# Row sums and end sums by reductions on VectorE, terms on GpSimd, and w1 split in place

### Which function is being tuned?

```python
# h: depthwise 3x3 conv (pad 1) + bias, then 8x8 mean pool: (128, 64, 64, 128) -> (128, 64, 128)
h = conv_and_pool(x, conv_w, conv_b)
h = concatenate([cls_tok broadcast, h], axis=1)              # 65 tokens of 128
a = layernorm(h)
# mixer: xs = a @ W_proj (4 of them), filters f = pe @ W_filt (3 of them), causal
y = xs[0]
for i in range(3):
    y = irfft(rfft(y) * rfft(f[i])) * xs[i + 1]              # along the tokens, padded to twice
h = h + y
b = layernorm(h)
# ffn: 8 experts of 128 x 512 x 128, all computed, the best two mixed by confidence
xn = layer_norm(b, ln_g, ln_b)
top_p, top_i = top_k(softmax(xn @ Wg), 2)
o[e] = gelu(xn @ W1[e] + b1[e]) @ W2[e] + b2[e]
combined = sum over the two of o[top_i] * top_p / sum(top_p)
out = h + layer_norm(b + combined, out_g, out_b)
```

### What was edited?

- The sums over a window's row are one tensor_reduce per row on VectorE (8 a tile, 1,024 values in, 128 out). The sum of the eight row sums and the sums of the two end columns are two further reductions (1,024 and 2,048 values in). The results go to small tiles of their own, and x is not written.
- GpSimd does no adds on x. It multiplies corners, edge rows, ends and total with the coefficients, four instructions a tile.
- The raw w1 has the bytes of its own low part (w1_lo), the split is done in place, and each expert's split waits for group 0's product with it. All loads of x follow in the order of tiles; a tile's load waits for the reductions and the corner terms of the tile three before.
- In the mixer, the imaginary products stay in PSUM, and the two sums read one operand there. The last y stays in PSUM, and h1 reads it there, one addition for each tile.
- Some small tiles share bytes (ident is one of the shift matrices, xhat is half of prod), with the waits for that. The scheduler's graph follows all this, so the order of work changes on every engine.

```diff
--- before.py
+++ after.py
-STAGE_TILE, STAGE_ROW = 2, POOL // 2
-ROW_PLAN = ((1, 3), (2, 4), (1, 5), (1, 2), (1, 6))
-ROW_AFTER = {2: (0,), 3: (1, 2), 4: (3,)}
-ROW_ADDS = len(ROW_PLAN)
-EDGE_STEPS, MID_STEPS = 8, 8
-EDGE_SCALED = 6
...
-POOL_ROWS = frozenset({(0, 0), (1, 1), (1, 2), (1, 4), (2, 2), (3, 2), (3, 3), (4, 1), (4, 3), (4, 4), (5, 0), (5, 1), (5, 3), (6, 3), (7, 1), (7, 4)})
...
+            for r in LOAD_ORDER:
+                put("DVE", 1150, w, "rows", t, r, [("load_x", t, r), ("edge_terms", t - 1, 0) if t else None])
+            put("POOL", 1400, w, "corner_terms", t, 0,
+                [("load_x", t, 0), ("load_x", t, POOL - 1), ("coef_copy", 0, 0), ("conv", t - 2, 0) if t > 1 else None])
+            put("POOL", 900, w, "edge_terms", t, 0,
+                [("rows", t, 0), ("rows", t, POOL - 1), ("coef_copy", 0, 0), ("conv", t - 2, 0) if t > 1 else None])
+            put("DVE", 2230, w, "ends", t, 0, [("rows", t, LOAD_ORDER[-1]), ("end_terms", t - 1, 0) if t else None])
+            put("DVE", 1150, w, "total", t, 0, [("rows", t, LOAD_ORDER[-1]), ("mid_terms", t - 1, 0) if t else None])
+            put("POOL", 900, w, "end_terms", t, 0,
+                [("ends", t, 0), ("coef_copy", 0, 0), ("conv", t - 2, 1) if t > 1 else None])
+            put("POOL", 460, w, "mid_terms", t, 0,
+                [("total", t, 0), ("coef_copy", 0, 0), ("conv", t - 2, 1) if t > 1 else None])
+            put("PE", 1500, w, "conv", t, 0, [("corner_terms", t, 0), ("edge_terms", t, 0), ("mats", 0, 0), old("pool", g - 1)])
+            put("PE", 750, w, "conv", t, 1, [("end_terms", t, 0), ("mid_terms", t, 0)])
...
-                put("DVE", 1600, w, "products", g, (k, t), [("dft", g, (k, t))])
+                put("DVE", 1400, w, "products", g, (k, t), [("dft", g, (k, t)), None if k else old("xhat_T", g - 1)])
...
-                put("POOL", 1225, 5, "split_lo", 0, e, [("split_hi", 0, e)])
+                put("POOL", 1350, 5, "split_lo", 0, e, [("split_hi", 0, e), ("ffn1", 0, (e, PAIRS - 1))])
...
-        ident = sb("ident_sb", [P, P])
+        mats = sb("mats", [P, 3, 3, P])
+        ident = mats[:, ALL, ALL, :]
...
         w1_hi = sb("w1_hi", [P, NE, HID], F32R)
+        with nc.sbuf_tensor("w1_raw", [P, NE, HID], F32) as w1_raw:
+            pass
         w1_lo = sb("w1_lo", [P, NE, HID], F32R)
...
-        w1_stage = xb[:, STAGE_TILE, STAGE_ROW:POOL, :].rearrange("p r n -> p (r n)")\
-            .rearrange("p (e h) -> p e h", e=NE)
...
+        row_total = sb("row_total", [P, POOL, CH])
+        alls = sb("alls", [P, 3, CH])
...
-        prod = sb("prod", [P, 4, TG, CH])
-
-        cls_part, cls_sum, cls_xhat = prod[:, 0:STAGES, 0, :], prod[:, STAGES, 0, :], prod[:, 0, 1, :]
+        prod = sb("prod", [P, 2, TG, CH])
...
-        xhat = sb("xhat", [P, TG, CH])
+        xhat = prod[:, 0]
...
-            def load_rows(t, rows):
+            def load_tile(t):
                 row = x.rearrange("b (i r) (j w) c -> b i r j (w c)", r=POOL, w=POOL)
                 if t >= XBUFS:
 
-                    eng.wait_ge(S["mid_steps"], MID_STEPS * (t - XBUFS + 1))
-                for r in rows:
+                    eng.wait_ge(S["rows_totalled"], POOL * (t - XBUFS + 1))
+                    eng.wait_ge(S["ends_totalled"], t - XBUFS + 1)
+                    eng.wait_ge(S["corner_terms_ready"], t - XBUFS + 1)
+                for r in LOAD_ORDER:
                     eng.dma_start(xb[:, t % XBUFS, r, :],
                                   row[t * IMG:(t + 1) * IMG, :, r].rearrange("b i j c -> (b i) j c"))\
                         .then_inc(x_row[t % XBUFS][r], XROW)
 
-            load_rows(0, LOAD_ORDER)
+            load_tile(0)
 
             for e in range(NE):
-                eng.dma_start(w1_stage[:, e, :], w1[:, e, :]).then_inc(w1_loaded[e], 16)
+                eng.dma_start(w1_raw[:, e, :], w1[:, e, :]).then_inc(w1_loaded[e], 16)
                 eng.dma_start(w2s[:, e, :, :], w2[:, e, :, :]).then_inc(w2_loaded[e], 16)
             for dst, src in out_w:
                 eng.dma_start(dst, src).then_inc(S["out_w_loaded"], 16)
-            load_rows(1, LOAD_ORDER)
-            load_rows(STAGE_TILE, [r for r in LOAD_ORDER if r < STAGE_ROW])
-
-            eng.wait_ge(S["ffn1_done"], PAIRS * NE)
-            eng.wait_ge(S["w1_hi_ready"], NE)
-            eng.wait_ge(S["w1_lo_ready"], NE)
-            load_rows(STAGE_TILE, [r for r in LOAD_ORDER if r >= STAGE_ROW])
-            for t in range(STAGE_TILE + 1, TILES):
-                load_rows(t, LOAD_ORDER)
+            for t in range(1, TILES):
+                load_tile(t)
 
             eng.wait_ge(S["cls_out_steps"], CLS_OUT + 16)
             eng.wait_ge(S["out_stored"], 16 * IMG * NG)
 
...
+        def waits_x(eng, t, r):
+            eng.wait_ge(x_row[t % XBUFS][r], XROW * (t // XBUFS + 1))
...
                 if stage == "split_lo":
                     eng.wait_ge(S["w1_hi_ready"], k + 1)
-                    eng.tensor_tensor(w1_lo[:, k, :], w1_stage[:, k, :], w1_hi[:, k, :].bitcast(F32), ALU.subtract)\
+                    eng.wait_ge(S["ffn1_done"], PAIRS * (k + 1))
+                    eng.tensor_tensor(w1_lo[:, k, :], w1_raw[:, k, :], w1_hi[:, k, :].bitcast(F32), ALU.subtract)\
                         .then_inc(S["w1_lo_ready"], 1)
-                if stage == "rows":
-                    add_rows(eng, g, k)
-                if stage == "edge":
-                    edge(eng, g, k)
+                if stage == "corner_terms":
+                    t = g
+                    if t == 0:
+                        eng.wait_ge(S["coef_ready"], 1)
+                    waits_x(eng, t, 0)
+                    waits_x(eng, t, POOL - 1)
+                    wait(eng, S["conv_edge_done"], t - 1)
+                    eng.tensor_tensor(terms[:, t % 2, EDGES, EDGES, :], cols[:, t % XBUFS, 0:POOL:POOL - 1, 0:POOL:POOL - 1, :],
+                                      coef[:, EDGES, EDGES, :], ALU.mult).then_inc(S["corner_terms_ready"], 1)
+                if stage == "edge_terms":
+                    t = g
+                    eng.wait_ge(S["rows_totalled"], POOL * t + 2)
+                    if t == 0:
+                        eng.wait_ge(S["coef_ready"], 1)
+                    wait(eng, S["conv_edge_done"], t - 1)
+                    eng.tensor_tensor(terms[:, t % 2, EDGES, ALL, :], row_total[:, 0:POOL:POOL - 1, :],
+                                      coef[:, EDGES, ALL, :], ALU.mult).then_inc(S["edge_terms_ready"], 1)
+                if stage == "end_terms":
+                    t = g
+                    eng.wait_ge(S["ends_totalled"], t + 1)
+                    if t == 0:
+                        eng.wait_ge(S["coef_ready"], 1)
+                    wait(eng, S["conv_done"], t - 1)
+                    eng.tensor_tensor(terms[:, t % 2, ALL, EDGES, :], alls[:, EDGES, :], coef[:, ALL, EDGES, :],
+                                      ALU.mult).then_inc(S["end_terms_ready"], 1)
+                if stage == "mid_terms":
+                    t = g
+                    eng.wait_ge(S["all_totalled"], t + 1)
+                    if t == 0:
+                        eng.wait_ge(S["coef_ready"], 1)
+                    wait(eng, S["conv_done"], t - 1)
+                    eng.tensor_tensor(terms[:, t % 2, ALL, ALL, :], alls[:, ALL, :], coef[:, ALL, ALL, :],
+                                      ALU.mult).then_inc(S["mid_terms_ready"], 1)
...
-                        last = mm(o, w1_stage[:, e, h], xn_f[:, 0:cols])
+                        last = mm(o, w1_raw[:, e, h], xn_f[:, 0:cols])
...
-                        eng.wait_ge(S["edge_steps"], EDGE_STEPS * t + EDGE_SCALED)
+                        eng.wait_ge(S["corner_terms_ready"], t + 1)
+                        eng.wait_ge(S["edge_terms_ready"], t + 1)
                         for n, (a, b) in enumerate(EDGE_TERMS):
                             last = mm(o, terms[:, t % 2, a, b, :], mats[:, a, b, :], n == 0, False)
                         last.then_inc(S["conv_edge_done"], 1)
                     else:
-                        eng.wait_ge(S["mid_steps"], MID_STEPS * (t + 1))
+                        eng.wait_ge(S["end_terms_ready"], t + 1)
+                        eng.wait_ge(S["mid_terms_ready"], t + 1)
                         for n, (a, b) in enumerate(MID_TERMS):
                             last = mm(o, terms[:, t % 2, a, b, :], mats[:, a, b, :], False, n == 2)
                         last.then_inc(S["conv_done"], 1)
...
                     (k, t), n = k, spectral_step(g, *k)
+                    eng.wait_ge(S["product_summed"], 2 * n + 2)
                     for m in range(2):
-                        eng.wait_ge(S["product_summed"], 2 * n + m + 1)
                         last = mm(CHAIN[t][:, CONVOLVED], idft[:, m, :], prod[:, m, t, :], False, m == 1)
                     last.then_inc(S["filtered"], 1)
...
-                    act(w1_hi[:, k, :], w1_stage[:, k, :]).then_inc(S["w1_hi_ready"], 1)
```

(123 more changed lines are left out.)

6 lines of the change are left out of this document (2 added, 4 removed).

### What did one profiled run look like?

One profiled execution on the slowest core, in us unless ns is written; L12 is line 12 of the kernel. 1 busy time (PEld: TensorE's weight loads), 2 busy tenths in 40 slices (PEclk: granted clock), 3 DMA queues, 4 the chain that ended last, 5 costly groups with the idle time before them and its releaser, 6 DMA issues.

```text
span 322.2 us, 4681 instructions; the slowest of 8 cores (317.6 to 322.2 us)
## 1 busy us (share of the span) xinstructions
PE 234.2 (73%) x1651; PEld 213.6 (66%) x1651; DVE 190.6 (59%) x516; ACT 93.4 (29%) x244; POOL 165.6 (51%) x171
## 2 busy tenths in 40 slices
PE   0052993896999649299856716945999999999980
PEld 0021693795998439299745706835999799989980
DVE  0157049465764689908589798697787367431230
ACT  0011501303552024015300014330156613746431
POOL 0198297796320999795799089893031300112003
PEclk9997897898699958758967565985999999999997
DMA  7899999920004999999999996000000000000000
GB/s 146 172 267 295 264 228 268 257 93 1 0 2 95 232 234 243 236 236 235 236 240 242 240 256 166 3 0 1 2 0 3 0 18 0 2 1 19 2 0 16
DMA packets 15240, 39.88 MB, mean 124 GB/s; under 512 B 2768, under 2 KB 4720, under 8 KB 15216
## 3 DMA queue, kind: packets, MB, share of 16 engines
q1 hardware_dynamic: 11808, 37.89, 49.0%
q10 hardware_dynamic: 3408, 1.70, 2.7%
HBM read 39.04 MB, written 0.53 MB: 123 GB/s over the span
## 4 chain that ended last, share of the span: by engine, by line
PE 40%; DVE 22%; DMA 11%; POOL 9%; issue 7%; ACTq 4%; ACT 3%; SPq 1%; POOLq 0%; DVEq 0%
PE bank L706 40%; DMA xb<-in_x 6%; DMA ln_bc<-in_ln_b 5%; DVE prod L1182 4%; ACTq L923 3%; DVE xb L561 3%; DVE terms L571 2%; DVE xb L585 2%; DVE xb L558 2%; POOL rstd L597 2%; POOL xb L585 1%; DVE xb L566 1%; DVE prod L1174 1%; DVE terms L570 1%; SPq L498 1%
## 5 line engine op out<-in xcount | busy, mean ns | idle before, releaser
L892 ACT ACTIVATE hid<-bank,b1s 128x256 f32<-128x256 f32 (+2 forms) x160 | 57.9, 434 | 89.2 <-PE bank L706 88.8
L706 PE MATMUL bank<-w2s,hid 128*128 128x128 f32 x512 | 70.4, 289 | 0.0
L706 PEld LDWEIGHTS bank<-w2s,hid 128*128 128x128 f32 x512 | 65.8, 204 | 1.3 <-issue 1.1
L585 POOL TENSOR_TENSOR xb<-xb 128x1024 f32<-128x1024 f32 x16 | 39.2, 2449 | 11.7 <-DVE xb L585 11.5
L706 PE MATMUL bank<-mats,terms 128*128 128x128 f32 x144 | 26.7, 348 | 25.3 <-DVE terms L571 24.7
L1224 DVE SCALAR_TENSOR_TENSOR acc<-bank,conf,acc 128x128 f32<-128x128 f32 x64 | 20.1, 346 | 40.2 <-PE bank L706 39.4
L585 DVE TENSOR_TENSOR xb<-xb 128x1024 f32<-128x1024 f32 x24 | 35.9, 1495 | 13.5 <-DMA xb<-in_x 7.7
L706 PE MATMUL bank<-xn_hi,w_hi 128*128 128x256 f32 (+1 forms) x128 | 41.9, 327 | 1.6 <-DVE xn_lo L1200 0.9
L706 PEld LDWEIGHTS bank<-mats,terms 128*128 128x128 f32 x144 | 23.9, 252 | 27.5 <-DVE terms L571 26.2
L706 PE MATMUL bank<-xn_lo,w_hi 128*128 128x256 f32 (+1 forms) x128 | 37.7, 295 | 0.0
L706 PE MATMUL bank<-xn_hi,w_lo 128*128 128x256 f32 (+1 forms) x128 | 37.7, 294 | 0.0
(11 more groups left out here) (149 smaller groups left out, 395.7 us busy)
## 6 DMA issues: line engine op xcount, KB each, us to landing
xb<-in_x SPq DMA_DIRECT2D x64, 512.0 KB, 19.3
xb<-in_w SPq DMA_DIRECT2D x8, 256.0 KB, 17.8
w2s<-in_w SPq DMA_DIRECT2D x8, 256.0 KB, 18.0
out_dram<-ot ACTq DMA_DIRECT2D x6, 64.0 KB, 2.2
hid<-in_w_proj ACTq DMA_DIRECT2D x1, 256.0 KB, 15.3
hid<-in_pe_mats ACTq DMA_DIRECT2D x1, 256.0 KB, 18.7
hid<-in_w_filt ACTq DMA_DIRECT2D x1, 192.0 KB, 17.2
dft_sb<-in_dft ACTq DMA_DIRECT2D x1, 128.0 KB, 17.2
```

Of the source, the lines that this page charges most:

```text
L585: eng.tensor_tensor(xb[:, b, dst, :], xb[:, b, dst, :], xb[:, b, src, :], ALU.add).then_inc(row_sum[b][n], 1)
L706: return nc.tensor.matmul(o, lhsT, rhs, start=start, stop=stop)
L892: return nc.scalar.activation(o, i, f, **kw)
```

### How fast was the old version?

| | |
|---|---|
| Median of 3 runs | 324.58 us (323.19 to 325.59) |
| The profiled execution's own time | 324.0 us |
| Span of its slowest core (core 5) | 322.2 us, granted clock 0.861 |
| Spans of the 8 cores | 317.6 to 322.2 us |
| TensorE matmul busy | 234.2 us, 73% |
| VectorE busy | 190.6 us, 59% |
| GpSimd busy | 165.6 us, 51% |
| ScalarE busy | 93.4 us, 29% |
| Loads and stores | 39.88 MB, mean 124 GB/s |

### Did it help?

The edit cost 7.1% of the run time.

The changed kernel takes 348.20 us (median of 4 runs, 346.01 to 349.33) against 325.08 us of the kernel before: a ratio of 1.071 with a 95% interval of 1.064 to 1.078. The forecast was 308 us, 295 to 323 us. In some runs of a kernel the cores of one die show a lower clock and the time is some per cent longer; the ratios leave such runs out, the medians count them.

A forecast was written before the change was run, and what follows sets the result against it. The feed of x was taken to bound the first 220 us, with VectorE limiting the return. About 22 us earlier, less 6 us for queueing and w1's late low half, gave 16 us gained: 308 us, range 295 to 323 us.

The forecast's parts named there:

- the price of the reductions: VectorE, from 75 us: 1,024 columns cost 1.14 us as in a quick add, 12.5 us a tile, 75 us for six tiles.
- 75 + 42 = 117 us: VectorE's gapless work from 75 us, reductions plus the rest; puts the last terms near 195 to 200 us instead of 220.
- the terms at 218 to 221 us: Taken as VectorE's last terms in the kernel before, just ahead of TensorE's solid last stretch.
- The rival of a slow reduction: Reductions over columns 512 bytes apart at half the add's rate, 25 us a tile, about 370 us; slower by over 1%: 0.12.
- The silence of the load queue: Load queue, 75 to 104 us: with w1 outside x's buffer, up to 29 us of silence goes.
- Contention with GpSimd: VectorE's product sums fall from 0.54 us toward 0.29 us without GpSimd's adds; some 30 sums save 7 us.
- Queueing of short steps, 6 us: The mixer's short steps queue behind 1.1 us reductions; an estimated 6 us lost, together with w1's low half waiting.
- The late split of w1: w1's low half now waits for group 0; its cost is part of the estimated 6 us loss.

### Why was the prediction wrong?

**The main cause.** The reductions read 8 values that lie 512 bytes apart (the ends and the total further or as far), and at such a stride VectorE needs 1.74 ns for a value and not 1.04 ns. A row takes 1,889 ns instead of 1,206 ns, all reductions together 162.6 us instead of 102.5 us, and VectorE is busy in 166.8 of the 170.2 us from 60 to 230 us. With as many values read in their order in memory, and nothing else changed, the kernel took 297.8 us against 348.2 us. The strided read thus costs 50.4 us and is the whole loss: without it the change is 27 us faster than the 324.4 us of the kernel before.

**The failed step: the price of the reductions.** The forecast gave 1,024 columns 1.14 us, as in a quick add, so 12.5 us a tile and 75 us for the six tiles after 75 us. That add read its columns one after the other; the reduction doesn't. Measured were 20.3 us a tile (162.6 / 8). The sum of VectorE's work after 75 us, 75 + 42 = 117 us, becomes 6 x 20.3 + 42 = 164 us, which would put the last sums near 240 us. They ended at 231.0 us: 129.2 us of reductions lay after 75 us, and only 23.7 us of other work came before the last of them, as the rest was left for later. With the values next to each other 75.2 us of reductions lay after 75 us, as forecast, and their whole was 102.5 us against 100 us.

**Two misreadings beside it.** The 1.14 us are not a whole add but the part of one that lay on the chain of waits. The add itself took 1.22 us (start us, us):

```profile
183.97 1.22 DVE L585 TENSOR_TENSOR xb<-xb 128x1024 f32<-128x1024 f32 x1
```

That is the 1,206 ns of a contiguous reduction, so it doesn't explain the miss. And the terms at 218 to 221 us weren't the last ones of the kernel before, as the forecast has it: they were those of the seventh tile, and the eighth's were done at 246.5 us while TensorE was busy with other work. The forecast moved the 220 us forward and left the rest as long as it was, and so it misses the kernel with contiguous reads too. There all sums were done at 179.7 us, not at 195 to 200 us, and what followed took 116.4 us, not 101.5 us. The two errors partly cancel: with the right rate 308 us would have been 10 us too high.

**The rival of a slow reduction.** The forecast named a reduction at half the add's rate, with 370 us, and gave all slower outcomes 12%. The measured rate is 1.22 / 1.89 = 0.65 of the add's, and 348 us was the result. It was a mechanism with no row to exclude it: the kernel before holds no reduction and no operand of this size with that stride. A sum that rests on VectorE alone, with no row for the new instruction's rate, deserved a wider range on that side. The Trainium skill, "SBUF — State Buffer", section "Door 1: The DMA port swizzle", speaks of lines of 16 bytes, in which accesses to the same line go at full rate if at least two fall into it, and each step to a new line pays. The strides of 8 and 16 bytes agree, with 1,207 ns where two reads share a line and 1,963 ns where each has its own. The same note counts four fp32 values as a free stride; at four values, 16 bytes, the reduction was already slow, and the measurement decides. The Trainium skill, "VectorE: DVE Perf Modes", section "Mode 1× (REGULAR) — the baseline", says that this mode takes fp32 and weird strides alike, at one result a cycle. This case differs from that, 1,889 against 1,206 ns, and the measurement decides.

**The silence of the load queue.** The forecast had up to 29 us of it go with the new place of w1, and it did go: the queue moved some 250 GB/s through those us. With only w1's place changed the kernel took 313.5 us, 10.9 us less than before, where the forecast had 16 us for load and sums together. In the changed kernel this gain stayed hidden behind VectorE. All of x had landed by 188 us, some 12 us earlier than before, with 43 us still to go to the end of the last reduction. The queue itself stood 60.9 us in total waiting for VectorE to give back buffers, once 37.8 us at a time.

**Contention with GpSimd.** The forecast had the product sums fall from 0.54 us to about 0.29 us and save some 7 us in the middle stretch. They measured 284 ns, 12.2 us less in all. Between 75 and 220 us the kernel before had 18 of them, not 30, but they took 14.3 us, and at 284 ns they are 5.1 us. The h1 additions went from 4.6 to 2.0 us in all. That step was right in size. The spread before and after (minimum, median and maximum ns, first and last start):

```profile
L1182 DVE TENSOR_TENSOR prod<-prod x48: 277/291/2444, 62.5 to 270.6; 128x128 f32<-128x128 f32 x48
L1156 DVE TENSOR_TENSOR prod<-prod,bank x48: 278/284/289, 54.5 to 294.0; 128x128 f32<-128x128 f32 x48
```

The traces also show what the operand in PSUM is worth by itself. Before, with both operands in SBUF, a pair of these sums took 0.49 us where GpSimd did nothing beside it, and 0.5 to 3.5 us beside GpSimd's adds and terms on x. After, three pairs ran beside a GpSimd instruction on SBUF (at 54.5, 107.3 and 187.1 us) and took 0.48 us like all others. So an idle GpSimd or the operand in PSUM would each have been enough here. The Trainium skill, "SBUF — State Buffer", section "Who interferes with whom", says that an instruction with two inputs in SBUF contends with GpSimd's reads and one with a single such input doesn't; these pairs agree.

**Queueing of short steps, 6 us.** This was too small. Group 1's confidences (the gate's weights, which its experts' results need) reached TensorE at 170.5 us, where they did at 123.5 us before, as the instructions for them stood in line behind reductions, and TensorE sat idle for 27.5 us at once from 200 to 227 us. Short reductions lessen this but don't end it: with the values next to each other the confidences came at 137.6 us and TensorE's longest wait of this kind was 17.0 us, with half of the values it was 14.1 us. In all three kernels 115.6 to 116.7 us and 825 to 836 matmuls follow the last reduction, against 101.5 us and 754 matmuls in the last stretch before. So at any rate of its reductions the new design leaves some 14 us more behind them, where the forecast had 6 us for all queueing; how much of the 14 us is queueing wasn't separated.

**The late split of w1.** It had its place in the 6 us and wasn't a cost that shows: GpSimd waited 7.5 us for TensorE before the splits, and the kernel with w1's place alone, which has the same late split, was faster.

### What carries over to other kernels?

Before an instruction is planned at the rate of another one, compare how they read: the distance in bytes between the values that follow each other counts as much as their number. A reduction over an outer axis is better laid out so that its values are neighbours, or done as adds of whole rows, whose reads are contiguous; neither was built here with the right sums. And when an engine gets all of a job that two shared, add up its busy time in the stretch with the pessimistic rate too: here it was 117 us in a stretch of 145 us (75 to 220 us) at one rate and 164 us at the other. Before a chain's last step is taken as the last of its kind, count: here one tile of eight was still open, behind a busy TensorE.

### What did the runs show of the hardware that I had not expected?

- A reduction of 1,024 fp32 values into 128 on VectorE has two prices with a step between them: 1,206 and 1,207 ns with values 4 and 8 bytes apart, 1,963 ns at 16, 1,999 ns at 32, and 1,865 to 1,897 ns from 64 to 512 bytes. Beyond 16 bytes the distance hardly matters.
- A sum of two 128 x 128 operands that both lie in SBUF took 277 ns alone and up to 2,444 ns beside GpSimd's work; with one operand in PSUM it took 278 to 289 ns, also beside a GpSimd instruction.
- Per value it is 1.04 ns for neighbours ((2,275 - 1,206) / 1,024) and 1.74 ns strided ((3,668 - 1,889) / 1,024), with 0.1 us fixed; 512 strided values took 1,030 ns.
- A planner with true durations gave a worse order (360.3 us) than with short ones (348.2 us): it filled VectorE's queue with 80 us of reductions ahead of a short chain that TensorE needed.
